# Selected tables are subtracted in three parts between the one-hots, and ScalarE rounds first in each step

## The chip, the cores and the metric

The kernel runs on one core of a Trainium2 chip. The metric is the time of one execution on the device, in microseconds. The engines are TensorE (PE in the profile, its weight loads PEld), VectorE (DVE), ScalarE (ACT), GpSimd (POOL) and SyncE (SP); each runs its own list of instructions in order and waits for others through semaphores.

## What is computed

A recommendation tower: for each of 512 samples, 26 rows of 128 numbers are looked up in 26 tables, all pairs of the 27 features (the dense one and the 26 rows) are multiplied, and the 351 products go with the dense features through three layers.

```python
e = jnp.stack([tbl_0[ids[:, 0]], tbl_1[ids[:, 1]], ..., tbl_25[ids[:, 25]]], axis=1)
combined = jnp.concatenate([dense_features[:, None, :], e], axis=1)      # 512 x 27 x 128
interactions = jnp.einsum('bfd,bgd->bfg', combined, combined)
z = interactions[:, iu, ju]                                              # upper triangle: 351 pairs
h = jnp.concatenate([z, r_dense_features], axis=1)
h = jnp.maximum(h @ W_top1 + b_top1, 0.0)                                # 479 -> 512
h = jnp.maximum(h @ W_top2 + b_top2, 0.0)                                # 512 -> 256
y = h @ W_top3                                                           # 256 -> 1
```

Tables have 1000 or 1250 rows where they are small, and 12500 or 125000 where they are large.

## The kernel before

The batch is cut into four tiles of 128 samples. A feature reaches `feat_t` (feature values on the partitions, samples along the row) in one of two ways.

Gathered features: GpSimd issues one indirect DMA per tile and feature (line 257), 69 in all: 18 for tile 0 and 17 for each later tile. Each writes 128 rows into its own place in `emb`, so no gather waits for a buffer; the queue waits only for the ids (line 253). TensorE transposes them in quads of up to four features (line 467) into one of three `ring` banks and ScalarE copies these to `feat_t` (`copy_quad`, line 374).

Selected features: nine small tables (seven of 1000 rows, two of 1250; the last one for tiles 1 to 3 alone) are loaded whole and the row is picked by a matmul with a one-hot matrix. A table lies on 125 partitions in 8 or 10 chunks of 128 columns (`CHUNKS`). For table s:
- SP loads the ids, spread over all partitions (`ids_all`, line 217), and the table (`table_raw`, line 224) into one of three buffers. From the fourth load on it first waits until VectorE has made the one-hots and the subtract, and ScalarE the last one-hots, of table s-3 (lines 214 to 216).
- ScalarE rounds the table to `table_hi` (`round_table`, line 351) and VectorE subtracts that from the table, `table_lo` (line 283).
- VectorE compares the ids with the row numbers of a chunk: one one-hot of 125 x 512 for each chunk (line 275), into one of 13 slots; the last chunk's one-hot (two for table 7) is made by ScalarE, in two operations (`make_last_hot`, lines 364 and 367).
- TensorE multiplies all chunks of `table_hi`, then all of `table_lo`, with the one-hots (`select`, line 489); a slot is free after its second use. It waits for `lo_ready` once, ahead of the second half. ScalarE copies the result to `feat_t` (`copy_selected`, line 383).

The order of the work is a table written by hand, `STEPS` (line 82): after which quad or Gram product which steps stand. Selections 0 to 4 stand one behind each quad of tile 0, selections 5 to 7 after its last quad, with two quads of tile 1, and selection 8 after the first Gram product. VectorE and ScalarE walk through the same table: at step `select` i VectorE makes the one-hots and the subtract of table i+1, and ScalarE makes `last_hot` of i+1, copies selection i and rounds table i+2 (lines 415 to 421; `AHEAD` is 2). Behind the selections come, for each tile, the Gram product (many small matmuls, line 604), the transposition of its pairs and the layers; they run one tile behind the gathers.

VectorE's `pairs`, `packed`, `h_t` and ScalarE's `pairs_t`, `h_t`, `y_row` belong to these later stages and are not touched.

Of the kernel before, what the change touches and what calls it, by code (L numbers as in the profile page):

```python
# [24 lines left out]
def dlrm_tower(nc, ids, picked_ids, picked_from, dense, tables, w1_pairs, w1_dense, b1, w2, b2, w3, out):  # L25
    fp32 = mybir.dt.float32
    fp32r = mybir.dt.float32r
    int32 = mybir.dt.int32
    ALU = mybir.AluOpType
# [5 lines left out]
    D = dense.shape[0]  # L35
# [3 lines left out]
    NS = picked_ids.shape[0]  # L39
# [3 lines left out]
    CHUNKS = [tbl.shape[0] // TROWS for tbl in picked_tables]  # L43
# [9 lines left out]
    LOADS = 3  # L53
    PARTS = 3
    AHEAD = 2

    SHIFTS = NF // 2
    PAIRS = NF * (NF - 1) // 2
# [64 lines left out]
    with ctx:  # L123
# [83 lines left out]
        @block.sync  # L207
        def _(sp):
            sp.dma_start(ids_sb[:], ids).then_inc(ids_in, 16)

            def load_table(s):
                if s >= LOADS:

                    sp.wait_ge(one_hot_ready, sum(MADE[:s - LOADS + 1]))
                    sp.wait_ge(lo_ready, s - LOADS + 1)
                    sp.wait_ge(last_hot_ready, sum(LAST[:s - LOADS + 1]))
                sp.dma_start(ids_all[:, s % LOADS, :],
                             picked_ids[s:s + 1, :].to_broadcast([P, BATCH])).then_inc(
                                 ids_all_in[s % LOADS], 16)
                n = CHUNKS[s]  # L220
                rows = picked_tables[s].rearrange("(p k) d -> p (k d)", k=n)

                for a, b in ((0, 112), (112, TROWS)):
                    sp.dma_start(table_raw[a:b, s % LOADS, 0:n * D], rows[a:b, :]).then_inc(
                        table_in[s % LOADS], 16)

            load_table(0)
            sp.dma_start(dense_t[:], dense).then_inc(dense_in, 16)
            for s in range(1, NS):
                load_table(s)  # L230

            for dst, src in ((w1p_sb[:], w1_pairs), (w1d_sb[:], w1_dense),
                             (w2_sb[:], w2.rearrange("(k p) n -> p k n", p=P)),
                             (b1_sb[:], b1), (b2_sb[:], b2), (w3_sb[:], w3)):
                sp.dma_start(dst, src).then_inc(weights_in, 16)

            sp.wait_ge(ring_copied, turns)
            sp.dma_start(out, y_row[:]).then_inc(y_out, 16)
            sp.wait_ge(y_out, 16)
# [21 lines left out]

        @block.vector
        def _(dve):
            def make_one_hot(s):

                n, before = CHUNKS[s], sum(MADE[:s])
                start = picked_from[s] * P

                dve.wait_ge(ids_all_in[s % LOADS], 16 * (s // LOADS + 1))
                for k in range(MADE[s]):  # L270
                    c = before + k
                    if c >= SLOTS:

                        dve.wait_ge(one_hot_used, c - SLOTS + 1)
                    last = nc.vector.tensor_scalar(one_hot[:, c % SLOTS, start:], ids_all[0:TROWS, s % LOADS, start:],  # L275
                                                   row_of[n][:, k:k + 1], None, ALU.is_equal)
                    last.then_inc(one_hot_ready, 1)

                dve.wait_ge(hi_ready, s + 1)
                if s >= PARTS:  # L280

                    dve.wait_ge(ring_filled, turn["select", s - PARTS] + 1)
                nc.vector.tensor_tensor(table_lo[:, s % PARTS, 0:n * D], table_raw[:, s % LOADS, 0:n * D],  # L283
                                        table_hi[:, s % PARTS, 0:n * D].bitcast(fp32),
                                        ALU.subtract).then_inc(lo_ready, 1)

            def layer1(t):
                if t == 0:
# [55 lines left out]
        def _(act):  # L344
# [68 lines left out]
            def take_steps(t, q):  # L413
                for step, i in steps_after(t, q):
                    if step == "select":
                        if i + 1 < NS:

                            make_last_hot(i + 1)
                        copy_selected(i)
                        if i + AHEAD < NS:  # L420
                            round_table(i + AHEAD)
                    if step == "quad":
                        copy_quad(*i)
                    if step == "place":

                        act.wait_ge(dense_in, 16)
                        nc.scalar.copy(feat_v[:, :, :, 0, :],
                                       dense_t[:].rearrange("d (t c i) -> d t c i", c=P // 2, i=2)
                                       ).then_inc(dense_placed, 1)
                    if step == "pairs":  # L430
                        copy_pairs(i)
                    if step == "layer1":
                        layer1(i)
                    if step == "layer2":
                        layer2(i)
                    if step == "layer3":
                        layer3(i)
# [16 lines left out]
        def _(pe):  # L454
# [15 lines left out]
            def select(s):  # L470
# [3 lines left out]
                pe.wait_ge(hi_ready, s + 1)  # L474
                for part in (table_hi, table_lo):
                    if part is table_lo:
                        pe.wait_ge(lo_ready, s + 1)
                    for k in range(CHUNKS[s]):
                        c = before + k
                        if k < MADE[s]:  # L480
# [192 lines left out]
```

## Time and profile before

| | |
|---|---|
| median of three runs | 119.57 us (119.47 to 121.6) |
| the profiled execution | 120.12 us, of which its span is 118.3 us |
| GpSimd busy | 76.2 us, 78 instructions |
| TensorE busy, weight loads busy | 92.8 us, 80.5 us |
| VectorE busy | 50.6 us, 101 instructions |
| ScalarE busy | 45.8 us, 81 instructions |
| mean granted TensorE clock | 0.928 |

The profiled execution lies 0.55 us above the median. Times in the views count from the first instruction of the span. Busy times are shares of an engine and not of the critical path; what holds the end is read from the chain of waits and from what the engines wait for.

### The profile page before, as it was taken

Reading aid. Unit: us, or ns where it says so; the run is one execution under the profiler, and the core shown is the slowest. Engines: PE = TensorE matmul, PEld = TensorE weight load, DVE = VectorE, ACT = ScalarE, POOL = GpSimd, SP = SyncE. Lnnn points to the kernel's source line nnn. Section 1 sums busy time; section 2 is a strip of 40 time slices with the busy share of each in tenths; the row PEclk is TensorE's granted clock in tenths of the full one; section 3 lists DMA queues with packets and bytes.
Section 4 is the critical chain, followed back from the end, with each engine's and each line's share of the span. In section 5 each row is a group of like instructions: output and inputs, shape, how many; then the busy total and the mean of one; then the engine's idle time right before and its main releaser. Section 6 shows DMA issues by size and latency. Waiting matters only on the chain.

```text
span 118.3 us, 3390 instructions
## 1 busy us (share of the span) xinstructions
PE 92.8 (78%) x1491; PEld 80.5 (68%) x1491; DVE 50.6 (43%) x101; ACT 45.8 (39%) x81; POOL 76.2 (64%) x78
## 2 busy tenths in 40 slices
PE   4929984958599999959999563099987496939993
PEld 4917664756488888749998452069975395839991
DVE  1099899586769999208021070000210602008020
ACT  5160877884739796500532032031310333100222
POOL 3777778777777887877777677677777773000000
PEclk9999999999999999999999965555999999995999
DMA  1899999999795999312112122121121121000000
GB/s 57 221 271 244 247 265 265 244 227 262 137 283 129 268 244 254 103 51 67 50 44 67 50 57 60 44 64 47 44 71 50 46 72 44 6 0 6 0 0 6
DMA packets 6429, 13.80 MB, mean 117 GB/s; under 512 B 2147, under 2 KB 2659, under 8 KB 6414
## 3 DMA queue, kind: packets, MB, share of 16 engines
q1 hardware_dynamic: 4206, 9.05, 30.7%
q0 software_dynamic: 2208, 4.53, 15.2%
q8 instruction: 12, 0.20, 0.7%
q14 instruction: 3, 0.02, 0.1%
HBM read 13.57 MB, written 0.00 MB: 115 GB/s over the span
## 4 chain that ended last, share of the span: by engine, by line
POOL 62%; issue 19%; PE 12%; DMA 4%; POOLq 1%; ACT 0%
POOL emb L257 62%; PE mlp_ps L503 3%; PE mlp_ps L552 2%; PE gram_ps L604 2%; PE ring L552 2%; DMA emb<-in_tbl_dram,ids_sb 2%; DMA ids_sb<-in_ids_dram 2%; POOLq L123 1%; PE ring L564 1%; PE ring L572 0%; PE ring L467 0%; PE pairs_t_ps L515 0%; ACT y_row L411 0%
## 5 line engine op out<-in xcount | busy, mean ns | idle before, releaser
L257 POOL DMA_INDIRECT emb<-in_tbl_dram,ids_sb x69 | 75.3, 1091 | 22.1 <-issue 20.7
L275 DVE TENSOR_SCALAR one_hot<-ids_all,row_of 125x512 fp32r<-125x512 int32 (+1 forms) x66 | 26.9, 477 | 8.7 <-PE ring L489 4.6
L467 PE MATMUL ring<-identity,emb 128*128 128x128 f32 x69 | 12.2, 309 | 13.5 <-DMA emb<-in_tbl_dram,ids_sb 11.7
L467 PEld LDWEIGHTS ring<-identity,emb 128*128 128x128 f32 x69 | 8.7, 155 | 16.7 <-DMA emb<-in_tbl_dram,ids_sb 13.7
L374 ACT COPY feat_t<-ring 128x512 f32<-128x512 f32 (+2 forms) x20 | 11.0, 568 | 21.3 <-PE ring L467 21.3
L489 PE MATMUL ring<-one_hot,table_hi 125*128 125x512 f32 (+1 forms) x66 | 16.7, 394 | 2.4 <-ACT table_hi L351 2.4
L604 PE MATMUL gram_ps<-feat_t 128*32 128x32 f32 x1024 | 13.2, 201 | 6.2 <-issue 5.7
L327 DVE STREAM_TRANSPOSE pairs<-gram_ps 128x864 f32<-128x864 f32 x4 | 7.5, 1884 | 23.2 <-PE gram_ps L604 23.2
L604 PEld LDWEIGHTS gram_ps<-feat_t 128*32 128x32 f32 x1024 | 11.4, 114 | 8.2 <-issue 7.3
L489 PE MATMUL ring<-one_hot,table_lo 125*128 125x512 f32 (+1 forms) x66 | 15.9, 382 | 0.0
L489 PEld LDWEIGHTS ring<-one_hot,table_hi 125*128 125x128 f32 x66 | 11.8, 189 | 4.6 <-ACT table_hi L351 2.7
L489 PEld LDWEIGHTS ring<-one_hot,table_lo 125*128 125x128 f32 x66 | 12.3, 188 | 2.2
L293 DVE TENSOR_SCALAR h_t<-mlp_ps,b_sb 128x128 f32<-128x128 f32 x8 | 2.4, 346 | 23.8 <-PE mlp_ps L503 23.8
L351 ACT CAST table_hi<-table_raw 125x1024 fp32r<-125x1024 f32 (+1 forms) x9 | 9.9, 1098 | 5.6 <-DMA table_raw<-in_tbl_dram 5.6
L503 PE MATMUL mlp_ps<-pairs_t,w1p_sb 117*128 117x128 f32 x96 | 11.9, 283 | 0.0
L283 DVE TENSOR_TENSOR table_lo<-table_raw,table_hi 125x1024 fp32r<-125x1024 f32 (+1 forms) x9 | 11.6, 1284 | 0.6 <-ACT table_hi L351 0.6
L503 PEld LDWEIGHTS mlp_ps<-pairs_t,w1p_sb 117*128 117x128 f32 x96 | 11.7, 202 | 0.0
L383 ACT COPY feat_t<-ring 128x512 f32<-128x512 f32 (+1 forms) x9 | 5.6, 626 | 13.5 <-PE ring L489 13.5
L364 ACT ACTIVATE distance<-ids_all,row_of 125x512 f32<-125x512 int32 (+1 forms) x10 | 7.1, 713 | 3.4 <-DMA ids_all<-in_picked_ids_dram 3.4
L398 ACT ACTIVATE h_t<-mlp_ps,b_sb 128x128 f32<-128x128 f32 x8 | 2.5, 363 | 12.7 <-PE mlp_ps L503 12.7
L572 PE MATMUL ring<-identity 128*128 128x128 f32 x26 | 5.7, 406 | 1.6 <-POOL identity L250 1.6
L572 PEld LDWEIGHTS ring<-identity 128*128 128x128 f32 x26 | 5.3, 310 | 1.6 <-POOL identity L250 1.6
(33 smaller groups left out, 68.9 us busy)
## 6 DMA issues: line engine op xcount, KB each, us to landing
table_raw<-in_tbl_dram SPq DMA_DIRECT2D x7, 448.0 KB
ids_all<-in_picked_ids_dram SPq DMA_DIRECT2D x9, 256.0 KB, 5.8
table_raw<-in_tbl_dram SPq DMA_DIRECT2D x2, 560.0 KB
emb<-in_tbl_dram,ids_sb POOLq DMA_INDIRECT x69, 3.7
w1p_sb<-in_w_pairs_dram SPq DMA_DIRECT2D x1, 702.0 KB
w_sb<-in_w_dram SPq DMA_DIRECT2D x1, 512.0 KB
table_raw<-in_tbl_dram SPq DMA_DIRECT2D x7, 52.0 KB
dense_t<-in_dense_dram SPq DMA_DIRECT2D x1, 256.0 KB, 5.7
```

Source lines behind the costliest of these rows:

```text
L257: pool.indirect_dma_start(emb[t][:, f - 1, :], None, tables[f - 1], bass.IndirectOffsetOnAxis(ap=ids_sb[:, t, f - 1:f], axis=0),).then_inc ...
L275: last = nc.vector.tensor_scalar(one_hot[:, c % SLOTS, start:], ids_all[0:TROWS, s % LOADS, start:], row_of[n][:, k:k + 1], None, ALU.is_e ...
L283: nc.vector.tensor_tensor(table_lo[:, s % PARTS, 0:n * D], table_raw[:, s % LOADS, 0:n * D], table_hi[:, s % PARTS, 0:n * D].bitcast(fp32) ...
L327: nc.vector.transpose(pairs[:].rearrange("p (i j) -> p j i", j=NF), gram_ps[:, :, 0:NF].rearrange("p g j -> p j g")).then_inc(pairs_ready, 1)
L351: nc.scalar.copy(table_hi[:, s % PARTS, 0:CHUNKS[s] * D], table_raw[:, s % LOADS, 0:CHUNKS[s] * D]).then_inc(hi_ready, 1)
L364: nc.scalar.activation(distance[:, h % 2, start:], ids_all[0:TROWS, s % LOADS, start:], ACT.Square, bias=row_of[CHUNKS[s]][:, k:k + 1], sc ...
L374: nc.scalar.copy(feat_v[:, t, :, features[0]:features[-1] + 1, :].rearrange("p c f i -> p f c i"), ring[n % RING][:, 0:len(features), :].r ...
L467: last = nc.tensor.transpose(ring[n % RING][:, k, :], emb[t][:, f - 1, :], identity[:])
L489: last = nc.tensor.matmul(ring[n % RING][:, first:TILES, :], part[:, s % PARTS, k * D:(k + 1) * D], rows, start=(k == 0 and part is table_hi),
L503: return nc.tensor.matmul(h1_ps[m], weights[:, m * P:(m + 1) * P], inputs, start=first and m < 2, stop=last, skip_group_check=True)
L572: nc.tensor.matmul(ring[n % RING][:, 0, :], identity[:], identity[:], start=True, stop=True)
L604: last = nc.tensor.matmul(gram_ps[BLK * c:BLK * (c + 1), g, :], sample, sample, start=True, stop=True)
```

## The change

Each subtract is cut into three (`PIECES`), by chunks of the table: 2, 3 and 3 chunks of eight, or 3, 3 and 4 of ten. The first two stand between VectorE's one-hots of the same table, ahead of the fourth last and the second last, the third behind them. The first waits for the rounding of the table (`hi_ready`) and for the release of the buffer. `lo_ready` now counts three for each table, on TensorE and on SP. In ScalarE's steps `round_table(i + AHEAD)` moves ahead of `make_last_hot(i + 1)` and `copy_selected(i)`.

```diff
+    PIECES = 3
...
-                    sp.wait_ge(lo_ready, s - LOADS + 1)
+                    sp.wait_ge(lo_ready, PIECES * (s - LOADS + 1))
...
+            def pieces_at(s):
+                return [MADE[s] - 2 * (PIECES - 1 - i) for i in range(PIECES - 1)]
+
+            def make_rest(s, piece):
+                n = CHUNKS[s]
+                if piece == 0:
+                    dve.wait_ge(hi_ready, s + 1)
+                    if s >= PARTS:
+                        dve.wait_ge(ring_filled, turn["select", s - PARTS] + 1)
+                a, b = n * piece // PIECES * D, n * (piece + 1) // PIECES * D
+                nc.vector.tensor_tensor(table_lo[:, s % PARTS, a:b], table_raw[:, s % LOADS, a:b],
+                                        table_hi[:, s % PARTS, a:b].bitcast(fp32),
+                                        ALU.subtract).then_inc(lo_ready, 1)
...
                 for k in range(MADE[s]):
                     c = before + k
+                    if k in pieces_at(s):
+                        make_rest(s, pieces_at(s).index(k))
...
-                dve.wait_ge(hi_ready, s + 1)
-                if s >= PARTS:
-                    dve.wait_ge(ring_filled, turn["select", s - PARTS] + 1)
-                nc.vector.tensor_tensor(table_lo[:, s % PARTS, 0:n * D], table_raw[:, s % LOADS, 0:n * D],
-                                        table_hi[:, s % PARTS, 0:n * D].bitcast(fp32),
-                                        ALU.subtract).then_inc(lo_ready, 1)
+                make_rest(s, PIECES - 1)
...
                     if step == "select":
+                        if i + AHEAD < NS:
+                            round_table(i + AHEAD)
                         if i + 1 < NS:
                             make_last_hot(i + 1)
                         copy_selected(i)
-                        if i + AHEAD < NS:
-                            round_table(i + AHEAD)
...
-                        pe.wait_ge(lo_ready, s + 1)
+                        pe.wait_ge(lo_ready, PIECES * (s + 1))
```

VectorE, tables 0 and 1 (the first of its work behind the row numbers), before:

```order
L275 TENSOR_SCALAR one_hot<-ids_all,row_of 125x512 x7
L283 TENSOR_TENSOR table_lo<-table_raw,table_hi 125x1024
L275 TENSOR_SCALAR one_hot<-ids_all,row_of 125x512 x7
L283 TENSOR_TENSOR table_lo<-table_raw,table_hi 125x1024
L275 TENSOR_SCALAR one_hot<-ids_all,row_of 125x512 x7
```

and of the change, for table 0 and the beginning of table 1:

```order
L293 TENSOR_SCALAR one_hot<-ids_all,row_of 125x512 x3
L276 TENSOR_TENSOR table_lo<-table_raw,table_hi 125x256
L293 TENSOR_SCALAR one_hot<-ids_all,row_of 125x512 x2
L276 TENSOR_TENSOR table_lo<-table_raw,table_hi 125x384
L293 TENSOR_SCALAR one_hot<-ids_all,row_of 125x512 x2
L276 TENSOR_TENSOR table_lo<-table_raw,table_hi 125x384
L293 TENSOR_SCALAR one_hot<-ids_all,row_of 125x512 x3
L276 TENSOR_TENSOR table_lo<-table_raw,table_hi 125x256
```

One operation of 1024 columns has become three of 256, 384 and 384, and the first two have moved ahead of four and of two one-hots.

ScalarE from its first last one-hot on, through the steps of selections 0 and 1 (`distance` and `last_hot` are the two operations of `make_last_hot`, CAST is `round_table`, COPY with 4x64x2 behind them `copy_selected`), before:

```order
L364 ACTIVATE distance<-ids_all,row_of 125x512
L367 ACTIVATE last_hot<-distance 125x512
L351 CAST table_hi<-table_raw 125x1024 x2
L364 ACTIVATE distance<-ids_all,row_of 125x512
L367 ACTIVATE last_hot<-distance 125x512
L383 COPY feat_t<-ring 128x4x64x2
L351 CAST table_hi<-table_raw 125x1024
L374 COPY feat_t<-ring 128x3x64x2
L364 ACTIVATE distance<-ids_all,row_of 125x512
L367 ACTIVATE last_hot<-distance 125x512
L383 COPY feat_t<-ring 128x4x64x2
L351 CAST table_hi<-table_raw 125x1024
```

and of the change:

```order
L375 ACTIVATE distance<-ids_all,row_of 125x512
L378 ACTIVATE last_hot<-distance 125x512
L362 CAST table_hi<-table_raw 125x1024 x3
L375 ACTIVATE distance<-ids_all,row_of 125x512
L378 ACTIVATE last_hot<-distance 125x512
L394 COPY feat_t<-ring 128x4x64x2
L385 COPY feat_t<-ring 128x3x64x2
L362 CAST table_hi<-table_raw 125x1024
L375 ACTIVATE distance<-ids_all,row_of 125x512
L378 ACTIVATE last_hot<-distance 125x512
L394 COPY feat_t<-ring 128x4x64x2
```

The rounding of table 2 has moved ahead of `last_hot` of table 1 and the copy of selection 0 (three CASTs stand in a row), that of table 3 ahead of `last_hot` of table 2 and the copy of selection 1.

## Rows read from the trace of the kernel before

**Rows 1.** The page: shares of the span in the chain that ended last.

```profile
POOL 62%; issue 19%; PE 12%; DMA 4%; POOLq 1%; ACT 0%
```

**Rows 2.** Groups of gathers: shape xcount | busy us, mean ns | idle; 5.5:49.1, then 49.2:99.

```profile
L257 POOL DMA_INDIRECT emb<-in_tbl_dram,ids_sb x27 | 35.5, 1315 | 8.2 <-issue 8.2
...
L257 POOL DMA_INDIRECT emb<-in_tbl_dram,ids_sb x40 | 37.8, 944 | 12.2 <-issue 12.2
```

**Rows 3.** Timeline (start us, us long, engine, line, operation): gathers and VectorE's operations.

```profile
10.16 2.85 DVE L275 TENSOR_SCALAR one_hot<-ids_all,row_of 125x512 fp32r<-125x512 int32 x7
...
11.46 1.28 POOL L257 DMA_INDIRECT emb<-in_tbl_dram,ids_sb  x1 [0.30 <-issue]
...
17.27 1.22 DVE L283 TENSOR_TENSOR table_lo<-table_raw,table_hi 125x1024 fp32r<-125x1024 f32 x1
17.39 2.02 POOL L257 DMA_INDIRECT emb<-in_tbl_dram,ids_sb  x1 [0.30 <-issue]
...
22.54 0.94 POOL L257 DMA_INDIRECT emb<-in_tbl_dram,ids_sb  x1 [0.31 <-issue]
22.55 1.25 DVE L283 TENSOR_TENSOR table_lo<-table_raw,table_hi 125x1024 fp32r<-125x1024 f32 x1
...
39.16 3.25 DVE L275 TENSOR_SCALAR one_hot<-ids_all,row_of 125x512 fp32r<-125x512 int32 x8
...
40.47 2.07 POOL L257 DMA_INDIRECT emb<-in_tbl_dram,ids_sb  x1 [0.30 <-issue]
...
42.33 1.49 DVE L283 TENSOR_TENSOR table_lo<-table_raw,table_hi 125x1280 fp32r<-125x1280 f32 x1
...
42.84 2.75 POOL L257 DMA_INDIRECT emb<-in_tbl_dram,ids_sb  x1 [0.31 <-issue]
```

**Rows 4.** VectorE's subtracts by shape, 5:49.1.

```profile
L283 DVE TENSOR_TENSOR table_lo<-table_raw,table_hi 125x1024 fp32r<-125x1024 f32 x7 | 8.6, 1226 | 0.6 <-ACT table_hi L351 0.6
...
L283 DVE TENSOR_TENSOR table_lo<-table_raw,table_hi 125x1280 fp32r<-125x1280 f32 x2 | 3.0, 1488 | 0.0
```

**Rows 5.** Timeline: ScalarE's last one-hot of table 1 and rounding of table 2.

```profile
13.98 0.63 ACT L367 ACTIVATE last_hot<-distance 125x512 fp32r<-125x512 f32 x1
...
15.90 1.05 ACT L351 CAST table_hi<-table_raw 125x1024 fp32r<-125x1024 f32 x1 [0.72 <-DMA table_raw<-in_tbl_dram]
```

**Rows 6.** Timeline: loads of tables 0, 3, 4 and 8, roundings of tables 0 and 3.

```profile
1.64 0.91 SPq L224 DMA_DIRECT2D table_raw<-in_tbl_dram  x2
...
7.93 1.04 ACT L351 CAST table_hi<-table_raw 125x1024 fp32r<-125x1024 f32 x1 [0.94 <-DMA table_raw<-in_tbl_dram]
...
10.32 0.35 SPq L217 DMA_DIRECT2D ids_all<-in_picked_ids_dram  x1
...
14.70 0.35 SPq L217 DMA_DIRECT2D ids_all<-in_picked_ids_dram  x1
...
19.75 1.06 ACT L351 CAST table_hi<-table_raw 125x1024 fp32r<-125x1024 f32 x1 [0.60 <-DMA table_raw<-in_tbl_dram]
...
35.32 0.35 SPq L217 DMA_DIRECT2D ids_all<-in_picked_ids_dram  x1
```

**Rows 7.** Timeline: TensorE behind the selections, and at the quads of later tiles.

```profile
44.91 1.98 PE L489 MATMUL ring<-one_hot,table_lo 125*128 125x512 f32 x8
...
47.17 0.93 PE L467 MATMUL ring<-identity,emb 128*128 128x128 f32 x7
...
71.86 1.12 PE L467 MATMUL ring<-identity,emb 128*128 128x128 f32 x4 [1.77 <-DMA emb<-in_tbl_dram,ids_sb]
...
76.73 1.11 PE L467 MATMUL ring<-identity,emb 128*128 128x128 f32 x4 [3.76 <-DMA emb<-in_tbl_dram,ids_sb]
...
100.48 0.44 PE L467 MATMUL ring<-identity,emb 128*128 128x128 f32 x2 [0.99 <-DMA emb<-in_tbl_dram,ids_sb]
```

**Rows 8.** Stretches: us, busy (instructions) by engine, granted clock, DMA share, GB/s.

```profile
77.80:82.40 4.60, 4.60 (x22) 4.00 (x22) 0.00 (x0) 1.34 (x3) 3.46 (x4) 0.50 0.22 56
...
105.00:110.00 5.00, 4.57 (x81) 4.53 (x81) 2.65 (x4) 0.20 (x1) 0.00 (x0) 0.66 0.01 3
```

## The prediction

> **What bounds the kernel now.** I read the page's chain of waits first, then the gathers by stretch, then single gathers beside VectorE's operations, then ScalarE, the load queue and TensorE. The chain is GpSimd's queue of gathers: POOL holds 62% of the span and "issue", mostly the 0.3 us between two gathers, another 19% [rows 1]. The queue has two speeds. The 27 gathers from 5.5 to 49.1 us take 1315 ns each, the 40 behind them 944 ns [rows 2]. No gather waits for a tile, so 27 x 0.371 = 10.0 us are lost in the first stretch alone, where VectorE makes one-hots and subtracts tables.
>
> The single rows tell how [rows 3]. The gather of 17.39 starts 0.12 us into a subtract that ends at 18.49; it takes 2.02 us and ends 0.92 us after the subtract, about a free gather's length. The gather of 22.54 starts 0.01 us ahead of a subtract and takes 0.94. So a gather needs something at its very start which a VectorE operation holds; it waits out the rest of that operation. One-hots hold it too: 11.46, inside a run of seven, takes 1.28. Two gathers lost several turns: 40.47 (2.07, three one-hots long) and 42.84 (2.75, a subtract and some one-hots).
>
> At 22.54 the subtract took 1.25 us against a usual 1.22, so the gather holds VectorE off by some 0.03 us at most. The Trainium skill (SBUF — State Buffer, "Who interferes with whom" and "SBUF: two separate sides") says that the port pair shared by VectorE and GpSimd is an exclusive lock: whoever starts first has it for the whole instruction and the other fully blocks. In VectorE's direction the row agrees; in the gather's it does not, and the measured 0.03 us is used. By the rule each new piece could also wait for a gather; that is the fourth rival.
>
> **The pieces.** A subtract takes 1226 ns for 1024 elements and 1488 for 1280 [rows 4], so 262 ns for 256 elements and some 180 fixed. Pieces of 256, 384 and 512 then take 0.44, 0.57 and 0.70 us. Neighbouring operations overlap by 0.08 us (the run of 39.16 ends at 42.41, the subtract behind it starts at 42.33) [rows 3], so what a subtract holds is 1.15 or 1.41 us before, and 0.36, 0.49, 0.49 (eight chunks) or 0.49, 0.49, 0.62 (ten) after: 0.19 us more for each table, 1.7 us more VectorE time in all. The one-hots hold 0.40 each: eight in 3.25 us.
>
> A gather that comes at a random moment meets an operation of hold h with chance h/43.5 and waits h/2. With 27 gathers the subtracts cost (27/43.5) x (7 x 1.15²/2 + 2 x 1.41²/2) = 4.1 us before. After it is (27/43.5) x (7 x (0.36² + 2 x 0.49²)/2 + 2 x (2 x 0.49² + 0.62²)/2) = 1.9 us. That is 2.2 us gained, while the one-hots (3.1 us by the same formula) stay. The formula gives 7.2 of the measured 10.0; the two repeated losses hold 0.79 + 1.47 = 2.3 us over a plain 1.28, most of the rest.
>
> Chance is not the whole of it. A gather that was released comes back 0.91 + 0.31 = 1.22 us later, and while VectorE works without a pause it always meets something. With pieces it meets operations of 0.36 to 0.49, so each gather still loses about a third of a microsecond; and VectorE's busy stretch gets longer (1.7 us of work, and stalls below), so two or three more gathers lose that much: 0.5 to 1.0 us back. I take 0.6 and a gain of 1.6 us. Its bounds come from the repeated losses: another 2.3 us if these vanish (3.9), or as many more (0.7 lost).
>
> **Rounding first.** ScalarE now waits for the landing of table s+2 before it makes the last one-hots of table s+1 and copies selection s. Its first victim is visible: the rounding of table 2 starts at 15.90 after a wait for the DMA, and last_hot of table 1 was done before it, at 13.98 + 0.63 = 14.61 [rows 5]. Now that follows at 16.95 + 1.36 = 18.3. TensorE's eighth matmul of table 1 waits for it, and so does SP: loads wait for last_hot of the table three before, so the load of table 4 goes out at 18.35 instead of 14.7. From then on there is a loop over two tables: load, landing, rounding, last_hot, next load but one. From issue to rounding a load took 6.3 us for table 0 (1.64 to 7.93) and 9.4 for table 3 in the crowded start (10.32 to 19.75) [rows 6]; I take 7.5, between the two. Table 4 is rounded at 25.85 to 26.9, last_hot of table 3 ends 28.25; table 6 at 35.8 to 36.85, last_hot of table 5 ends 38.2; table 8 lands at 45.75, rounding takes 1.27 and the two last one-hots of table 7 take 2.72, to 49.75. The ten matmuls with table_lo of that selection took from 44.91 to 47.17 [rows 7], 2.3 us: TensorE is through at 52.05 instead of 47.17. So ScalarE's new order makes TensorE 4.9 us later.
>
> What hides it: no gather waits for TensorE, and TensorE waits for gathers at 71.86 (1.77 us) and 76.73 (3.76) [rows 7], 5.5 us. With the gathers 1.6 us earlier it is 4.9 + 1.6 - 5.5 = 1.0 us late after the second wait, and there is 0.99 us at 100.48 for that; also, the 22 matmuls from 77.8 to 82.4 ran at a granted 0.50 of the clock, that is 1.2 GHz, right behind the second wait [rows 8], and with shorter waits some of them may get 2.4 GHz and return up to 2.3 us. I cost the order at nothing, but the cover is just as large as the cost. If it were gone, it would cost all of the 4.9 us.
>
> SP's other loads: the weights follow the load of table 8 (38.25 instead of 35.3) and are first wanted in work that comes 4.9 us later itself, so nothing. VectorE's first piece of each table waits for the rounding before its last four one-hots: for table 0, rounded from 7.93 to 9.0, the three pieces and four one-hots then hold VectorE for 2.9 us, to 11.9, where the subtract alone ended at 10.2. TensorE's first selection ends up to 1.7 us later, inside the same cover.
>
> **The sum.** Against its own execution, 118.3 us of span in a run of 120.12: 120.12 - 1.6 = 118.5. The median is 0.55 below that run, so 119.57 - 1.6 = 118.0 us.
>
> **The rivals.**
> First, a larger gain: the repeated losses go too and the rhythm costs nothing, up to 3.9 us, 115.7 us. For it: long trains of one-hots, in which both fell, are now cut. Against: they may be chance.
> Second, no gain: gathers caught by pieces just as often, as 0.7 us worse to 0.7 better: 118.9 to 120.3. For it: 27 operations with two inputs instead of nine, no pause between them.
> Third, slower: TensorE becomes the bound through ScalarE's order. If a load takes the 9.4 us of table 3, three loops add 5.7 us, TensorE is 10.6 late, and after the 5.5 + 0.99 us of waits 119.57 + 10.6 - 6.5 = 123.7; with one loop so slow 119.9. It decides from a lag of some 9 us on. Against it: from 25 us on less is loaded, so 7.5 is more likely than 9.4.
> Fourth, the lock works in both directions: 18 more operations, each with a chance of 35.5/43.5 = 0.82 to meet a gather and half of 0.94 us to wait, are 6.9 us of VectorE; TensorE would be 11.8 late and the end at about 124.9. The row of 22.54 speaks against it.
> TensorE's clock gives either sign: the stretch from 105 to 110 had a mean of 0.66 [rows 8], and losing or doubling it moves the end by 1.7 us.
>
> **How the numbers follow.** Two per cent (2.4 us) is about what a measurement of this kernel can tell from no change: faster means under 117.2, slower over 122.0. The forecast (117.2 to 118.9) has 0.40, the first rival 0.30, the second 0.20, the third 0.08, the fourth 0.02. The range from 115.8 to 120.3 takes in the bounds of the first two rivals and leaves out the third and fourth and the first one's far end: it should hold 8 in 10; forecast alone 117.2 to 118.9. Faster 0.30, the same 0.60, slower 0.10.
>
> **What would show it.** Right: gathers before 49 us average 1.25 us or less, none over 2; the last gather starts near 96.4; from there to the end 20.3 us as before. ScalarE waits for table_raw in four or more steps, and the load of table 8 goes out near 38. TensorE reaches the first Gram product near 53 but still waits at the quads of tile 2. Wrong: if the last gather starts at 98 or later the pieces bought nothing; if TensorE has no wait left before the last quad, the order of ScalarE sets the end.

## The result and the profile of the changed kernel

The changed kernel takes 115.72 us (median of four, 114.72 to 117.21) beside 119.69 us before (119.47 to 121.6): 0.9647 of the time, 95% interval 0.9564 to 0.9729. That is 4.0 us or 3.5% faster, just under the range that was predicted, and the figure that the first rival gave (115.7). Executions more than 1.5% above the fastest of their kernel are left out of the ratios, and where only one of a kernel was left its time stands alone, without a ratio.

The profiled execution took 114.72 us, with a span of 112.1. From its page: engines, granted clock by slices, the shares of the chain that ended last, and the group of gathers.

```profile
span 112.1 us, 3408 instructions
...
PE 92.7 (83%) x1491; PEld 78.6 (70%) x1491; DVE 52.6 (47%) x119; ACT 45.4 (40%) x81; POOL 71.2 (64%) x78
...
PEclk9995589999999999976999999999999999999999
...
POOL 61%; issue 20%; PE 9%; DMA 4%; DVE 2%; POOLq 1%; ACT 0%
...
L258 POOL DMA_INDIRECT emb<-in_tbl_dram,ids_sb x69 | 70.3, 1018 | 22.0 <-issue 20.7
```

In this execution the chain is still the queue of gathers, as in [rows 1], and it is 5 us shorter: GpSimd is busy for 71.2 us instead of 76.2. The groups of gathers (shape xcount | busy us, mean ns | idle), first up to 49.1 us, then up to 52.8, where the last table is done, and behind it:

```profile
L258 POOL DMA_INDIRECT emb<-in_tbl_dram,ids_sb x32 | 34.9, 1089 | 9.8 <-issue 9.8
...
L258 POOL DMA_INDIRECT emb<-in_tbl_dram,ids_sb x34 | 37.0, 1089 | 10.4 <-issue 10.4
...
L258 POOL DMA_INDIRECT emb<-in_tbl_dram,ids_sb x33 | 31.2, 946 | 10.1 <-issue 10.1
```

Up to 49 us 32 gathers fit where 27 did [rows 2], and one takes 1089 ns instead of 1315. A free one takes 946, as against 944 before. Over all 69, what a gather takes beyond 0.944 us adds up to 10.2 us before and 5.1 after. The last gather starts at 92.87 us instead of 98.00, and that is the gain; the tail behind it is 19.25 us, 20.31 before.

How gathers and VectorE now run together, in the timeline (start us, us long, engine, line, operation):

```profile
9.39 0.90 DVE L293 TENSOR_SCALAR one_hot<-ids_all,row_of 125x512 fp32r<-125x512 int32 x2
9.43 0.97 POOL L258 DMA_INDIRECT emb<-in_tbl_dram,ids_sb  x1 [0.30 <-issue]
10.21 0.55 DVE L276 TENSOR_TENSOR table_lo<-table_raw,table_hi 125x384 fp32r<-125x384 f32 x1
10.67 0.89 DVE L293 TENSOR_SCALAR one_hot<-ids_all,row_of 125x512 fp32r<-125x512 int32 x2
10.71 0.97 POOL L258 DMA_INDIRECT emb<-in_tbl_dram,ids_sb  x1 [0.31 <-issue]
11.48 0.55 DVE L276 TENSOR_TENSOR table_lo<-table_raw,table_hi 125x384 fp32r<-125x384 f32 x1
...
18.45 0.87 DVE L293 TENSOR_SCALAR one_hot<-ids_all,row_of 125x512 fp32r<-125x512 int32 x2
18.93 1.78 POOL L258 DMA_INDIRECT emb<-in_tbl_dram,ids_sb  x1 [0.30 <-issue]
19.24 0.55 DVE L276 TENSOR_TENSOR table_lo<-table_raw,table_hi 125x384 fp32r<-125x384 f32 x1
```

The gathers of 9.43 and 10.71 start 0.04 us behind the displayed start of a one-hot, while the piece ahead of it still drains, and lose only 0.03 us. The gather of 18.93 is the only long one that is left: it starts 0.08 us into the second one-hot (18.85), is not let in when that ends at 19.32, and waits for the piece behind it as well (19.79; 0.92 us later it ends). At 40.47 before [rows 3] a gather missed its release too, there with another one-hot next in line.

ScalarE, SP (SPq) and TensorE in the same timeline, where the prediction followed the new order of rounding:

```profile
16.07 1.05 ACT L362 CAST table_hi<-table_raw 125x1024 fp32r<-125x1024 f32 x1 [2.43 <-DMA table_raw<-in_tbl_dram]
...
17.77 0.63 ACT L378 ACTIVATE last_hot<-distance 125x512 fp32r<-125x512 f32 x1
...
18.49 0.35 SPq L218 DMA_DIRECT2D ids_all<-in_picked_ids_dram  x1
...
36.92 0.35 SPq L218 DMA_DIRECT2D ids_all<-in_picked_ids_dram  x1
...
47.19 0.50 PE L500 MATMUL ring<-last_hot,table_hi 125*128 125x512 f32 x1 [1.73 <-ACT last_hot L378]
...
52.68 0.93 PE L478 MATMUL ring<-identity,emb 128*128 128x128 f32 x7
53.65 2.70 PE L615 MATMUL gram_ps<-feat_t 128*32 128x32 f32 x164
...
73.77 1.89 PE L478 MATMUL ring<-identity,emb 128*128 128x128 f32 x15
```

TensorE comes out of the selections at 52.68 instead of 47.17 [rows 7]. At 73.77 it takes fifteen transposes in a row without a wait; before, it waited twice there, for 5.5 us. From the list of waits of the changed kernel (engine, line, releaser: us in total, times, longest):

```profile
ACT table_hi L362 <- DMA table_raw<-in_tbl_dram: 14.6, 9, 3.6
...
PE ring L500 <- ACT last_hot L378: 5.2, 6, 1.7
...
PEld ring L478 <- DMA emb<-in_tbl_dram,ids_sb: 0.3, 1, 0.3
```

All that TensorE still waits for gathers is 0.3 us in this execution. The windows that answer to [rows 8] (us, busy by engine, granted clock, DMA share, GB/s):

```profile
77.80:82.40 4.60, 4.60 (x43) 4.53 (x41) 0.89 (x3) 0.90 (x3) 3.62 (x4) 1.00 0.19 57
105.00:110.00 5.00, 5.00 (x47) 4.69 (x45) 0.96 (x3) 1.14 (x4) 0.00 (x0) 1.00 0.00 0
```

Both stretches now run at a granted 1.00 (2.4 GHz), where it was 0.50 and 0.66; the work in them is not quite the same, since it comes earlier.

### The profile page after: what moved, and what is told of

It is laid out like the page before. It is cut to its first block, busy times and chain, and to the rows that moved or that the text cites. A ratio compares the mean times of both kernels' runs of the same rounds, so it can differ in the third digit from the quotient of the medians.

```text
span 112.1 us, 3408 instructions
## 1 busy us (share of the span) xinstructions
PE 92.7 (83%) x1491; PEld 78.6 (70%) x1491; DVE 52.6 (47%) x119; ACT 45.4 (40%) x81; POOL 71.2 (64%) x78
## 4 chain that ended last, share of the span: by engine, by line
POOL 61%; issue 20%; PE 9%; DMA 4%; DVE 2%; POOLq 1%; ACT 0%
POOL emb L258 61%; PE mlp_ps L514 3%; PE gram_ps L615 2%; DMA emb<-in_tbl_dram,ids_sb 2%; DVE pairs L338 2%; DMA ids_sb<-in_ids_dram 2%; POOLq L124 1%; PE ring L575 1%; PE ring L563 1%; PE mlp_ps L563 1%; PE pairs_t_ps L526 1%; PE ring L583 0%; PE ring L478 0%; DVE packed L348 0%; ACT y_row L422 0%
## 5 line engine op out<-in xcount | busy, mean ns | idle before, releaser
L258 POOL DMA_INDIRECT emb<-in_tbl_dram,ids_sb x69 | 70.3, 1018 | 22.0 <-issue 20.7
L293 DVE TENSOR_SCALAR one_hot<-ids_all,row_of 125x512 fp32r<-125x512 int32 (+1 forms) x66 | 28.6, 481 | 7.4 <-DMA ids_all<-in_picked_ids_dram 4.4
L500 PE MATMUL ring<-one_hot,table_hi 125*128 125x512 f32 (+1 forms) x66 | 18.3, 420 | 3.3 <-ACT table_hi L362 3.3
L500 PE MATMUL ring<-one_hot,table_lo 125*128 125x512 f32 (+1 forms) x66 | 18.5, 427 | 0.0
L615 PE MATMUL gram_ps<-feat_t 128*32 128x32 f32 x1024 | 14.0, 201 | 5.2 <-issue 4.7
L276 DVE TENSOR_TENSOR table_lo<-table_raw,table_hi 125x384 fp32r<-125x384 f32 (+2 forms) x27 | 14.2, 526 | 3.8 <-ACT table_hi L362 3.8
L500 PEld LDWEIGHTS ring<-one_hot,table_lo 125*128 125x128 f32 x66 | 14.0, 213 | 2.8
L478 PE MATMUL ring<-identity,emb 128*128 128x128 f32 x69 | 10.1, 276 | 1.6 <-ACT feat_t L385 1.5
L500 PE MATMUL ring<-last_hot,table_hi 125*128 125x512 f32 (+1 forms) x10 | 4.8, 475 | 5.2 <-ACT last_hot L378 5.2
L500 PEld LDWEIGHTS ring<-last_hot,table_hi 125*128 125x128 f32 x10 | 2.0, 201 | 7.8 <-ACT last_hot L378 7.7
```

The lines of the kernel that those rows point to most:

```text
L258: pool.indirect_dma_start(emb[t][:, f - 1, :], None, tables[f - 1], bass.IndirectOffsetOnAxis(ap=ids_sb[:, t, f - 1:f], axis=0),).then_inc ...
L276: nc.vector.tensor_tensor(table_lo[:, s % PARTS, a:b], table_raw[:, s % LOADS, a:b], table_hi[:, s % PARTS, a:b].bitcast(fp32), ALU.subtra ...
L478: last = nc.tensor.transpose(ring[n % RING][:, k, :], emb[t][:, f - 1, :], identity[:])
L500: last = nc.tensor.matmul(ring[n % RING][:, first:TILES, :], part[:, s % PARTS, k * D:(k + 1) * D], rows, start=(k == 0 and part is table_hi),
L615: last = nc.tensor.matmul(gram_ps[BLK * c:BLK * (c + 1), g, :], sample, sample, start=True, stop=True)
```

## The experiments

Five theories stand in the expectations. **S**: only the length of one VectorE operation counts, as in the formula of the prediction. **R**: what counts is the rhythm, two one-hots and a piece of 384 columns taking 1.27 us, close to the 1.25 us of a gather and its pause. **O**: ScalarE's new order makes the room. **H** is S for a subtract that is left whole; **P** says that its place in the train of one-hots is what counts. The first four kernels ran on one chip, the next four on a second, the last four on a third, each beside the kernel before. Where no ratio is given, the reading rests on the gathers of the profile more than on the time.

One table serves all of them. It is worked out from the single gathers up to the end of the last table: a gather's loss is what it takes beyond 0.944 us, and it is put down to the VectorE operation that was running when it started (of two that overlap, the later). A gather that is let in at that operation's end ends 0.81 to 0.95 us behind it; those that end more than 1.0 us behind it missed that release, and stand in the last column (they are contained in the others).

| kernel | profiled execution, us | lost, started in a subtract: us (gathers) | started in a one-hot | all | of that, release missed |
|---|---|---|---|---|---|
| before | 120.12 | 6.0 (7) | 4.0 (14) | 10.0 | 2.9 (2) |
| the change | 114.72 | 1.3 (6) | 3.6 (22) | 4.9 | 0.8 (1) |
| the change, second profile | 115.31 | 2.3 (10) | 2.4 (18) | 4.6 | 0 |
| the change, third profile | 115.69 | 0.4 (3) | 4.6 (24) | 5.1 | 0.8 (1) |
| pieces only | 115.06 | 0.3 (2) | 4.3 (25) | 4.6 | 0.8 (1) |
| pieces only, second profile | 113.27 | 1.2 (3) | 3.0 (23) | 4.2 | 0 |
| rounding first only | 120.9 | 5.3 (6) | 5.7 (14) | 11.0 | 2.6 (1) |
| whole, between one-hots | 120.91 | 8.0 (9) | 2.4 (11) | 10.4 | 3.1 (1) |
| two pieces | 118.11 | 1.8 (4) | 6.1 (20) | 8.0 | 4.2 (4) |
| four pieces | 116.37 | 1.3 (7) | 5.9 (19) | 7.2 | 4.1 (6) |
| three pieces, all behind | 116.57 | 3.5 (9) | 3.8 (17) | 7.4 | 2.4 (1) |
| even pieces of 384 | 114.24 | 0.1 (2) | 4.1 (27) | 4.2 | 0 |
| even pieces of 342 | 114.04 | 1.2 (4) | 2.9 (22) | 4.1 | 0 |
| even pieces of 342, second profile | 114.47 | 1.6 (5) | 3.0 (21) | 4.7 | 0 |

Each row is one execution, with its time beside it; those of longer executions (118.11 us for two pieces, beside 116.32 for the quickest; 120.9 for rounding first, beside 116.27) may show more loss than is usual.

**The pieces alone, and the order alone.** The first has the change without ScalarE's new order, the second the kernel before with it.

```diff
                     if step == "select":
-                        if i + AHEAD < NS:
-                            round_table(i + AHEAD)
                         if i + 1 < NS:
                             make_last_hot(i + 1)
                         copy_selected(i)
+                        if i + AHEAD < NS:
+                            round_table(i + AHEAD)
```

> The three pieces as in the change, ScalarE's steps in the order of the kernel before. Theory R (rhythm): a piece of 384 columns and two one-hots take 1.27 us of VectorE, a gather and the pause behind it 1.25 to 1.28, so the next gather comes just as a piece ends and loses almost nothing. The pieces alone then give the whole gain on the gathers: those of the first 50 us take about 1.05 to 1.1 us, the last gather starts at 91.5 to 93.5, TensorE waits for gathers again, and the time is within 1 us of the change's 115.7. Theory S (short holds): the gain is the shorter rest of an operation that a gather meets, the formula of the prediction; it does not need ScalarE's order either, and gives the same here. Theory O (order): ScalarE's order stretches VectorE's work and so makes room for the gathers; without it more than half of the gain is gone, 117.5 or more.

> One subtract per table as before, ScalarE rounds first in each step. R and S: the gathers lose as before, 8 to 11 us in all, the last one starts at 96.5 to 98.5. TensorE is 4 to 6 us later at the first Gram product; the waits of 5.5 us at the quads of tile 2 cover it, so the time is 118 to 121. O: the gathers lose 2 us less or better, and the time is under 118.

The pieces alone took 114.46 us beside 118.63: 0.9667 (0.9551 to 0.9783). The order alone took 118.28: 0.9877 (0.9749 to 1.0005). The groups of gathers up to 49.1 us, first of the pieces alone, then of the order alone:

```profile
L258 POOL DMA_INDIRECT emb<-in_tbl_dram,ids_sb x32 | 34.9, 1089 | 9.8 <-issue 9.8
```

```profile
L257 POOL DMA_INDIRECT emb<-in_tbl_dram,ids_sb x28 | 37.4, 1336 | 8.5 <-issue 8.5
```

O falls: the pieces bring the whole gain without the order, and the order leaves the gathers as slow as they were (its own interval reaches 1). What the order costs is seen on TensorE, at the first Gram product, in the timelines of the kernel before, of the pieces alone and of the order alone:

```profile
48.16 2.40 PE L604 MATMUL gram_ps<-feat_t 128*32 128x32 f32 x164
```

```profile
45.14 2.07 PE L615 MATMUL gram_ps<-feat_t 128*32 128x32 f32 x122
```

```profile
50.36 1.66 PE L604 MATMUL gram_ps<-feat_t 128*32 128x32 f32 x130
```

With the pieces, the order makes it 8.5 us later (53.65 against 45.14), without them 2.2 (50.36 against 48.16 before), where the expectation had 4 to 6. With the pieces alone TensorE's wait for gathers, which the order eats up, is still there, in that kernel's list of waits:

```profile
PE ring L478 <- DMA emb<-in_tbl_dram,ids_sb: 6.8, 5, 4.4
...
ACT table_hi L362 <- DMA table_raw<-in_tbl_dram: 4.2, 3, 3.3
```

**Four pieces, and two.** `PIECES = 4` in the change; `PIECES = 2` in the kernel with the pieces alone.

> As the change, with four pieces per table (256 columns each in the tables of eight chunks), two one-hots between them. VectorE's period is then 2 x 0.40 + 0.34 = 1.14 us. R: that is out of step with a gather's 1.25 to 1.28, each gather comes deeper into an operation than the one before until it is caught: the gathers lose about 2 us more than in the change, the last starts near 94.5 to 95.5, time 117 to 118.5. S: shorter holds, so a little less is lost (1.7 instead of 1.9 us by the formula) and the time is that of the change or 0.3 us under it, 115.4 to 115.8.

> As e1_pieces_only with two pieces per table (512 columns each in tables of eight chunks), two one-hots between them and five ahead. R: the period of 1.27 is gone; the gathers lose 5.5 to 7 us, the last starts at 93.5 to 95, 116 to 117.5 us. S: holds of 0.62, by the formula 2.4 us on the subtracts against 1.9 with three pieces: 0.5 us over e1.

Four pieces took 117.38 us: 0.9916 (0.9876 to 0.9955), less than a third of the gain of three although no hold is longer and most are shorter. Two took 116.32 us in one execution, beside 117.57 to 118.87 for the kernel before; its gathers lost 8.0 us in the profiled one, more than the 5.5 to 7 that R allowed. S falls as the only cause. The table says why: with four pieces six gathers missed a release, with two pieces four, and that is 4.2 and 4.1 us. Without those gathers the losses are 3.1 us for four pieces, 3.7 for two, 3.8 to 4.6 for three between the one-hots and 7.1 to 8.4 for the whole subtract: four, three and two are close together, and all far from the whole one. A missed release in the kernel with four pieces (timeline):

```profile
17.43 0.87 DVE L293 TENSOR_SCALAR one_hot<-ids_all,row_of 125x512 fp32r<-125x512 int32 x2
...
17.90 1.65 POOL L258 DMA_INDIRECT emb<-in_tbl_dram,ids_sb  x1 [0.30 <-issue]
...
18.23 0.41 DVE L276 TENSOR_TENSOR table_lo<-table_raw,table_hi 125x256 fp32r<-125x256 f32 x1
```

It starts 0.07 us into the second one-hot (17.82 to 18.30) and ends at 19.55, 0.91 us behind the piece that follows. All six look like this one: a start 0.07 or 0.08 us into a one-hot with a piece next in line. Here two one-hots and a piece take 1.13 us, less than the 1.25 us of a gather. R foretold this loss; that the starts come back to this place because the two rhythms differ fits the rows, but was not tested by itself.

**Three pieces, all behind the one-hots.**

```diff
             def pieces_at(s):
-                return [MADE[s] - 2 * (PIECES - 1 - i) for i in range(PIECES - 1)]
+                return [MADE[s] for i in range(PIECES - 1)]
...
-                make_rest(s, PIECES - 1)
+                for piece in range(PIECES):
+                    make_rest(s, piece)
```

> As the change, with the three pieces one behind the other after all one-hots of the table; the holds are those of the change, the rhythm of two one-hots and a piece is gone. R: the gathers lose 2 to 3 us more than in the change, time 117 to 119. S: the holds are the same and so is the loss, 115.2 to 116.2.

It took 116.47 us: 0.9845 (0.977 to 0.9919), a little under half of the gain. The holds are those of the change, so S falls here too: nine gathers that started in a piece lost 3.5 us, 2.4 of them one that missed its release. R had the loss right (2.5 us over the change) but not the time, which it put at 117 to 119.

**A whole subtract between the one-hots.** In the kernel with the pieces alone, one undivided subtract ahead of the fourth last one-hot:

```diff
-    PIECES = 3
+    PIECES = 1
...
-                return [MADE[s] - 2 * (PIECES - 1 - i) for i in range(PIECES - 1)]
+                return [MADE[s] - 4]
...
-                make_rest(s, PIECES - 1)
```

> VectorE subtracts each table whole, as before, but ahead of its fourth last one-hot, where the change has its first piece; ScalarE's order is that of before. Theory H (a gather that starts inside a subtract waits out its rest, so the length of one hold decides): holds are 1.15 us again, the gathers up to 49 us lose 9 to 11 us in all, and the time is that of the kernel before within 1 us. Theory P (what cost so much was the place: a subtract behind a train of seven or eight one-hots; cutting the train is what helps): the gathers lose 5 to 7 us and the time is 2.5 to 4 us under the kernel before.

It took 118.49 us in one execution, beside 118.14 to 119.08 for the kernel before. Its group of gathers up to 49.1 us, and a piece of its timeline:

```profile
L258 POOL DMA_INDIRECT emb<-in_tbl_dram,ids_sb x27 | 35.5, 1313 | 8.2 <-issue 8.2
```

```profile
17.74 1.22 DVE L276 TENSOR_TENSOR table_lo<-table_raw,table_hi 125x1024 fp32r<-125x1024 f32 x1
...
17.85 4.03 POOL L258 DMA_INDIRECT emb<-in_tbl_dram,ids_sb  x1 [0.30 <-issue]
...
18.87 2.88 DVE L293 TENSOR_SCALAR one_hot<-ids_all,row_of 125x512 fp32r<-125x512 int32 x7
```

1313 ns, where before has 1315. The place alone brings nothing, so P falls and H holds: what has to be cut is the subtract. The gather of 17.85 missed the end of the subtract and of several one-hots behind it, 4.03 us in all; a train that is cut once still does this.

**Even pieces.** To test R, the rhythm was made the same over all tables: the pieces alone, with one more one-hot of each table but the first given to ScalarE, and three pieces of 384 columns (the third written two chunks further, where TensorE reads it, so that it overlaps none) or of 341 and 342.

```diff
-    LAST = [2 if n > 8 and first == 0 else 1 for n, first in zip(CHUNKS, picked_from)]
+    LAST = [1] + [2] * (NS - 1)
-    HOTS = 3
+    HOTS = 4
-    SLOTS = 13
+    SLOTS = 12
...
+                if n == 8:
+                    a = (0, 384, 640)[piece]
+                    b = a + 384
...
```

and for 341 and 342, in place of the last three lines shown:

```diff
-                a, b = n * piece // PIECES * D, n * (piece + 1) // PIECES * D
+                a, b = n * D * piece // PIECES, n * D * (piece + 1) // PIECES
```

> From e1_pieces_only: ScalarE makes two last one-hots of every table but the first (VectorE six instead of seven; 12 slots instead of 13, four last_hot buffers), and each table of eight chunks is subtracted in three pieces of 384 columns, of which one overlaps the piece before it by 128 columns (written to a place of its own that nobody reads). VectorE then runs two one-hots and a piece, 1.27 us, three times per table, with nothing uneven between. R (rhythm): each gather comes just as a piece ends and loses 0.02 to 0.05 us; only the first table and the last two lose more: 2 to 3.5 us in all against e1's 4.9; the last gather starts at 90.5 to 92; TensorE is 3 to 4 us later at the first Gram product than in e1 and still waits for gathers; 113 to 114.5 us. S (short holds): the pieces hold 3 x 0.49 instead of 0.36 + 2 x 0.49 and cost 0.3 us more, one-hots 0.4 less: the time of e1.

> As e5_even_384, but the table is cut into three even pieces of 341, 341 and 342 columns without overlap: less work and shorter holds, period 2 x 0.40 + 0.43 = 1.23 us, just under a gather's 1.25. R: each gather comes 0.02 later into the operation behind a piece than the one before, until that operation catches it for 0.3 us or more: the gathers lose 4 to 7 us, the last starts at 93 to 95, 115.5 to 117.5 us, that is 2 us or more over e5. S: 0.4 us less than e5.

384 columns took 112.2 us in one execution, beside 117.57 to 118.87; 342 columns 114.4 us, 0.9679 (0.9602 to 0.9756). Over all 69 gathers they lose 4.3 and 4.4 us, the change 4.8 to 5.2 in its three profiles. R, in the exact form that was tested, missed both: the matched 384 lose more than it allowed, and the 342, at the low edge of its loss, were faster than it allowed. Neither misses a single release. Why the matched rhythm doesn't settle at the cheap place is in the timeline of the 384:

```profile
16.22 1.15 POOL L258 DMA_INDIRECT emb<-in_tbl_dram,ids_sb  x1 [0.30 <-issue]
17.68 1.15 POOL L258 DMA_INDIRECT emb<-in_tbl_dram,ids_sb  x1 [0.30 <-issue]
...
16.48 0.55 DVE L280 TENSOR_TENSOR table_lo<-table_raw,table_hi 125x384 fp32r<-125x384 f32 x1
16.94 1.06 DVE L297 TENSOR_SCALAR one_hot<-ids_all,row_of 125x512 fp32r<-125x512 int32 x2
17.93 0.55 DVE L280 TENSOR_TENSOR table_lo<-table_raw,table_hi 125x384 fp32r<-125x384 f32 x1
```

Each gather starts some 0.13 us into the second one-hot of a pair and takes 1.15 us; and the pair of one-hots takes 1.06 us instead of the 0.89 of the changed kernel. The gather in its turn holds VectorE up by 0.17 us, VectorE's period grows from 1.27 to 1.45 us (16.48 to 17.93), the gather's from 1.25 to 1.46 (16.22 to 17.68), and so they stay for whole tables.

**The change, the pieces alone and the even pieces again.**

> The change itself, for a comparison with the others on one chip. R and S: 0.960 to 0.973 of the kernel before.

> The pieces alone, with ScalarE's order of before, beside the change and the even parts on one chip. If ScalarE's new order is free but useless, the time is that of the change within 1 us (ratio to before 0.96 to 0.975). If the order is worth something through TensorE's shorter waits, the change is 1 us or more faster than this.

> Three equal parts of 341 or 342 columns with one more of VectorE's one-hots for each table but the first given over to VectorE, ScalarE's order of before. If its lead of the last comparison is real, 114 to 115 us and 0.5 to 1.5 us under the change; if it was the chip, within 0.5 us of the change.

> The change again, for the comparison with the two others on one chip: ratio to before between 0.96 and 0.98.

On the second chip the change took 115.68 us beside 118.87: 0.9776 (0.9661 to 0.9891), above the 0.960 to 0.973 that were expected. On the third it took 115.35 us beside 118.91: 0.9626 (0.952 to 0.9732); the pieces alone 114.14: 0.9625 (0.9523 to 0.9726); the even 342 columns 114.93 (113.46 to 115.47). The lead that the even 342 had on the second chip is not there against the pieces alone on the third, and against the change it is 0.4 us, within the half that was to mean "the chip"; the 112.2 us of the even 384 is one execution, and that it is the best version isn't shown. On one chip the pieces alone and the change have nearly the same interval, so neither is shown to be ahead; their medians lie 1.2 us apart, the pieces alone in front.

What ends last is not the same in the three profiles of the change. In the first it is the queue of gathers. The shares of the chain, from the pages of the second and the third, and then of the pieces alone (second profile):

```profile
PE 44%; DMA 23%; issue 10%; DVE 9%; ACT 6%; SPq 5%
...
PE 44%; DMA 24%; DVE 10%; issue 10%; ACT 6%; SPq 5%
...
POOL 61%; issue 21%; PE 9%; DMA 4%; DVE 2%; POOLq 1%; ACT 0%
```

No gather is in the chain of the second and third; its DMA is the loads of `table_raw`, the later ones behind a last one-hot as in the loop that the prediction followed, and from the selections on it is mostly TensorE, which waits for no gather at all there. Its last Gram product starts 4.09 and 3.99 us behind the start of the last gather, as against 3.53 in the first profile, 3.45 and 3.40 with the pieces alone and 3.44 before. So in two of three profiles ScalarE's order sets the end, by some 0.6 us.

The tail behind the last gather was 19.25, 20.06 and 19.88 us in three profiles of the change and 20.61 and 19.11 in two of the pieces alone. The 1.06 us by which the tail of the first pair differed can't be put down to the change, and neither can the clock of 105 to 110 us.

## Why the prediction was wrong, and where it was right

**What bounds the kernel: right for the kernel before, and on the edge for the changed one.** The queue of gathers was the chain. Afterwards it was in one profile of three; in the other two it would have ended some 0.6 us ahead of TensorE. The time moved with the gathers: 5.1 us of the 6.2 that the span of the profiled pair lost lie before the start of the last one. The hold at a gather's start is what made them slow: shorter subtracts, faster gathers, and nothing else in the change did it (pieces alone, order alone, whole subtract moved).

**The pieces' cost: right.** Predicted 0.44, 0.57 and 0.70 us. The subtracts of the changed kernel by shape, 5:54:

```profile
L276 DVE TENSOR_TENSOR table_lo<-table_raw,table_hi 125x384 fp32r<-125x384 f32 x18 | 9.9, 551 | 0.6 <-ACT table_hi L362 0.6
...
L276 DVE TENSOR_TENSOR table_lo<-table_raw,table_hi 125x256 fp32r<-125x256 f32 x7 | 2.9, 420 | 3.2 <-ACT table_hi L362 3.2
L276 DVE TENSOR_TENSOR table_lo<-table_raw,table_hi 125x512 fp32r<-125x512 f32 x2 | 1.4, 678 | 0.0
```

**What a subtract costs the gathers: right before, too large after.** The formula had 4.1 us before and 1.9 after. In the profiled pair gathers that started in a subtract lost 6.0 and 1.3. Of the 6.0, 1.8 belong to the gather of 42.84 [rows 3], which missed its release; the other 4.2 us are the formula's 4.1. Afterwards chance would have let about nine gathers start in a piece; six did, and ten and three in the other two profiles of the change (2.3 and 0.4 us): the average of the three, 1.3, is 0.6 under the formula. Over all operations it had 7.2 us before and 5.0 after; without the missed releases the table has 7.1, and then 4.1, 4.6 and 4.2. So the formula came close, and what failed are the two terms that were set beside it.

**The repeated losses, put at nothing in the sum: the larger step that failed.** They stood only as a bound, at 2.3 us, with 3.9 as the far end of the gain and the first rival's figure, which had a chance of 0.30. In the table missed releases fell from 2.9 us to 0.8, none and 0.8. "They may be chance" was the reason against it. They are not spread evenly: over the fourteen profiles, of 65 gathers that started in a one-hot with a subtract next in line 13 missed the release, of some 160 with another one-hot next only one (starts while the operation before still drained are left out). But pieces as such don't cure it, as two and four pieces show. The exact place seems to count: starts 0.07 or 0.08 us into a one-hot ahead of a piece, where nine of ten missed it, came once, never and twice in the three profiles of the change, and six times with four pieces. Nothing in the rows of before told that; the rival deserved more than 0.30, and no row would have made it certain. That three pieces keep clear of that place is therefore in part luck.

**"So each gather still loses about a third of a microsecond" and "I take 0.6 and a gain of 1.6 us": the smaller step that failed.** It takes for granted that a gather which was let in meets the next operation half way through. The first 32 gathers lost 1089 - 944 = 145 ns each. In the three profiles of the change 14 or 15 of 34 lost under 0.05 us: they fell on the seam of two operations, as at 9.43 and 10.71, or found VectorE waiting. The 0.6 us given back did not come.

So the 5.1 us that the gathers of the profiled pair gained are 2.1 us of missed releases (2.9 less 0.8) and 3.0 us of single holds (7.1 less 4.1), where the prediction had none of the first and 2.2 - 0.6 of the second. The medians differ by 4.0 us only; the profiled execution of before lay 0.4 us above its median, that of the change 1.0 under its own. The split rests on that one execution of the kernel before. How usual its two missed releases are isn't shown, but the two other kernels with a whole subtract had one each, of 2.6 and 3.1 us.

**Rounding first: right in its parts.** The load of table 4 was put at 18.35 and came at 18.49, that of table 8 at 38.25 and came at 36.92; TensorE's end of the selections at 52.05 and came at 52.68. ScalarE waits for table_raw nine times. That it costs nothing held only about: the pieces alone and the change on the third chip have 0.9625 and 0.9626, but TensorE set the end by some 0.6 us in two profiles of three. The prediction still saw waits at the quads of tile 2. The gathers came 5 us sooner instead of 1.6, and the cover was used up to the last 0.3 us in one profile and wholly in the two others. The sign that it gave for this, no wait left before the last quad, came true there. So the third rival (0.08) has its mechanism, at some 0.6 us instead of the 4.1 of its 123.7: the loads were about as fast as forecast, and it was the faster gathers that took the cover away.

**The other rivals.** No gain (0.20) describes the whole subtract in another place, not this change. The lock in both directions (0.02) was dismissed by one row, 22.54, from which the prediction took 0.03 us as the most that a gather holds VectorE. That bound was wrong: it is some 0.2 us (one-hots of 0.68 us instead of 0.48) where VectorE's next operation is due 0.5 to 0.8 us behind the gather's start. Not the 6.9 us that were feared, though: VectorE's work up to the end of the last subtract came out 3.5 us later than before in the change (51.73 against 48.19), and 2.0 earlier with the pieces alone (46.17).

## What to carry to other kernels

Where one engine's operation holds another's queue at the start of each entry, count the entries by what they start in and what they lose; here cutting the long operation paid about what chance says, and the losses that repeat come on top or not, as the two rhythms fall. How many pieces are best could not be worked out from the lengths: two and four gained less than three, so try the neighbours of the number that you choose. An edit that makes another engine late is free only while its waits last; here it used them up without giving anything back, and a larger gain elsewhere then made that engine the one that ends last.

## What was not expected of the hardware

- **A gather also holds VectorE, but briefly.** With even pieces of 384 a pair of one-hots beside a gather takes 1.06 us instead of 0.89. The Trainium skill (SBUF — State Buffer, "SBUF: two separate sides") has the pair of ports that VectorE and GpSimd share locked for the whole of the instruction that comes first; in this direction the runs show some 0.2 us of a gather's 0.94.
- **The seam of two operations is a race.** Of 28 gathers that started 0.03 to 0.06 us behind the displayed start of a one-hot, while the operation before still drained, 20 took 0.94 to 0.98 us and eight took 1.25 to 1.36; what decides it isn't shown.
- **A release can be missed.** The longest are 4.03 us (whole subtract between one-hots), 3.54 (rounding first only) and 3.34 (three pieces, all behind). Which operation stands next matters, as counted above; what decides it within one such place stays open, since starts 0.13 or 0.14 us into a one-hot with a piece next were let in 41 times and once were not.
